# Two heads ahead in relative attention, one opening block, paired plain scores and joined norms in a four-layer network

**Trace summary.** The page is one execution under the profiler, slowest core; times in us unless marked ns, Lnnn a source line. Parts: engine busy times, 40 slices in busy tenths (PEclk is TensorE's granted clock), DMA queues, the critical chain, the costliest instruction groups (busy, mean ns, idle before and its releaser), DMA issues. The chain is left out here.

```text
span 373.6 us, 6549 instructions; the slowest of 8 cores (366.3 to 373.6 us)
## 1 busy us (share of the span) xinstructions
PE 330.9 (89%) x2418; PEld 284.7 (76%) x2418; DVE 190.3 (51%) x592; ACT 152.1 (41%) x312; POOL 63.8 (17%) x79
## 2 busy tenths in 40 slices
PE   1697979978799799999989989998989998899986
PEld 1697649658799677689989977887879986876664
DVE  1767216134655299866652131667552148366056
ACT  3031841543261556243254434654153534204623
POOL 0112871811159200110100010000000020200010
PEclk9999998999899899999999999999999999976899
DMA  6296000006820000036000004444000000000000
GB/s 107 76 306 172 2 0 3 1 3 216 266 111 1 0 2 0 2 133 207 0 2 4 0 2 116 144 143 138 26 1 2 3 0 3 0 0 2 0 2 15
DMA packets 9320, 20.61 MB, mean 55 GB/s; under 512 B 1060, under 2 KB 7368, under 8 KB 8648
## 3 DMA queue, kind: packets, MB, share of 16 engines
q1 hardware_dynamic: 9288, 20.19, 18.0%
HBM read 16.90 MB, written 3.28 MB: 54 GB/s over the span
## 5 line engine op out<-in xcount | busy, mean ns | idle before, releaser
L81 PE MATMUL psum<-w_columns 128*128 128x128 f32 x592 | 85.0, 296 | 0.3 <-PEq L385 0.3
L81 PEld LDWEIGHTS psum<-w_columns 128*128 128x128 f32 x592 | 77.8, 208 | 2.4 <-issue 1.2
L117 POOL TENSOR_TENSOR a_xn_inv<-a_xn_var,w_columns 128x1 f32<-128x1 f32 x6 | 3.4, 571 | 88.5 <-DVE a_xn_var L108 88.5
L998 ACT ACTIVATE m2a_hid<-psum,w_columns 128x256 f32<-128x256 f32 x32 | 12.4, 478 | 11.4 <-PE psum L39 11.4
L998 ACT ACTIVATE m2b_hid<-psum,w_columns 128x256 f32<-128x256 f32 x32 | 12.4, 478 | 11.4 <-PE psum L39 11.4
L957 PE MATMUL psum<-w_m_w,m2b_hid 128*128 128x128 f32 x128 | 15.8, 277 | 0.5 <-ACT m2b_hid L998 0.5
L957 PE MATMUL psum<-w_m_w,m2a_hid 128*128 128x128 f32 x128 | 15.8, 277 | 0.5 <-ACT m2a_hid L998 0.5
L957 PEld LDWEIGHTS psum<-w_m_w,m2b_hid 128*128 128x128 f32 x128 | 14.9, 192 | 0.9 <-ACT m2b_hid L998 0.7
L957 PEld LDWEIGHTS psum<-w_m_w,m2a_hid 128*128 128x128 f32 x128 | 14.9, 192 | 0.9 <-ACT m2a_hid L998 0.7
L1901 ACT ACTIVATE a_p<-a_p,a_nmax 128x256 f32<-128x256 f32 x16 | 8.0, 500 | 17.9 <-DVE a_nmax L1930 17.9
L1356 DVE TENSOR_TENSOR_SCAN a_clamped<-a_clamp_coef,a_bounds 128x512 f32<-128x512 f32 x12 | 14.3, 1199 | 0.0
(11 more groups left out here) (600 smaller groups left out, 815.0 us busy)
## 6 DMA issues: line engine op xcount, KB each, us to landing
a_scratch<-a_pos SPq DMA_DIRECT2D x8, 384.0 KB, 2.5
shared<-in_m_w SPq DMA_DIRECT2D x1, 2048.0 KB, 11.3
w_m_w<-in_m_w SPq DMA_DIRECT2D x1, 2048.0 KB
a_shifted<-a_scratch SPq DMA_DIRECT2D x8, 256.0 KB, 2.7
shared<-in_m_up SPq DMA_DIRECT2D x1, 1792.0 KB, 10.0
w_a_w<-in_a_w SPq DMA_DIRECT2D x1, 1536.0 KB, 14.7
w_a_w_rel<-in_a_w_rel SPq DMA_DIRECT2D x1, 1024.0 KB, 7.8
w_a_w<-in_m_pick SPq DMA_DIRECT2D x1, 896.0 KB, 12.1
```

Of the source, the lines that this page charges most:

```text
L81: nc.tensor.matmul(m.psum[:, bank, 0:P], m.ident, m.ones, start=True, stop=True)
L998: last = nc.scalar.activation(hid[:, e % 2, c * SEQ:(c + 1) * SEQ], ps_up(e)[:, c * SEQ:(c + 1) * SEQ], ACT.Gelu, bias=m.m2_b1[:, e * C + ...
```

**Timings so far.**

| what | value |
|---|---|
| median of 3 runs | 375.82 us (375.18 to 376.08) |
| profiled execution: time, span | 375.4 us, 373.6 us |
| spans of the other seven cores | 366.3 to 370.1 us |
| PE busy | 330.9 us (89%) |
| DVE busy | 190.3 us (51%) |
| ACT busy | 152.1 us (41%) |
| POOL busy | 63.8 us (17%) |
| mean granted TensorE clock, slowest core / fastest | 0.968 / 0.981 |

**Task.**

```python
x = x + 0.5 * ffn_ternary(layernorm(x))   # w1, w2: round(w / mean|w|) clipped to -1..1, scaled back
x = x + local_attn(global_latent_attn(layernorm(x)))
x = x + 0.5 * ffn_ternary(layernorm(x))
x = x + 0.5 * moe_gated(layernorm(x)); x = x + state_space(layernorm(x)); x = x + 0.5 * moe_gated(layernorm(x))
x = x + 0.5 * moe_gelu(layernorm(x));  x = x + relative_attn(layernorm(x)); x = x + 0.5 * moe_gelu(layernorm(x))
x = x + 0.5 * moe_common(layernorm(x)); x = x + full_attn(layernorm(x));    x = x + 0.5 * moe_common(layernorm(x))

# ffn_ternary: h = gelu(ln1(z) @ w1.T + b1); y = ln2(h) @ w2.T + b2, hidden 512
# relative_attn, 8 heads of 128: a = softmax((q*s + b1) @ k.T + relative_shift((q*s + b2) @ rel_k.T)); y += (a @ v) @ w_out
# full_attn, 16 heads of 8: a = softmax(q @ k.T / sqrt(8)); y = a @ v
```

**Modification.** The opening becomes one block, `first_ffn`: the two weights have load groups of their own, each has its own mean and scale, the input's norm waits for the constants alone, and squares move from VectorE to ScalarE. A norm's two tiles go through as one group (`TOGETHER`), except in the gated and gelu expert layers and wherever `APART` is given; the local attention's rms norm is grouped in the same way. In full attention the plain scores of heads 0 to 9 are issued in pairs that alternate between two row groups, those of heads 0 to 7 over four banks, with more `keep_warm` matmuls around them. In relative attention scores and the values' projection go two heads ahead, with three value buffers.

```diff
+TOGETHER, APART = ((0, 1),), ((0,), (1,))
+def make_norm(nc, m, ctx, tag, kinds, groups=TOGETHER):
...
+def norm_begin(nc, nm, group, src):
+    tiles = slice(group[0], group[-1] + 1)
+    for t in group:
+        nc.vector.bn_stats(nm.stats[:, t, :], src(t))
     nc.vector.drain()
-    nc.vector.bn_aggr(nm.mv[:, t, :], nm.stats[:, t, :])
+    for t in group:
+        nc.vector.bn_aggr(nm.mv[:, t, :], nm.stats[:, t, :])
     nc.vector.drain()
     for k, ((factor, term), _) in enumerate(nm.kinds):
-        last = nc.vector.tensor_scalar(nm.var[:, t, k:k + 1], nm.mv[:, t, 1:2], factor, term, ALU.mult, ALU.add)
+        last = nc.vector.tensor_scalar(nm.var[:, tiles, k], nm.mv[:, tiles, 1], factor, term, ALU.mult, ALU.add)
     last.then_inc(nm.var_ready, 1)
 def norm_power(nc, pool, m, nm):
-    n = len(nm.kinds)
-    for t in range(NT):
-        pool.wait_ge(nm.var_ready, t + 1)
-        nc.gpsimd.tensor_tensor(nm.inv[:, t, :], nm.var[:, t, :], m.neg_half[:, 0:n], ALU.pow).then_inc(nm.inv_ready, 1)
-def norm_end(nc, dve, nm, t, src):
-    dve.wait_ge(nm.inv_ready, t + 1)
-    for k, (_, dst) in enumerate(nm.kinds):
-        nc.vector.tensor_scalar(tile(dst, t), src, nm.mv[:, t, 0:1], nm.inv[:, t, k:k + 1], ALU.subtract, ALU.mult)
+    for g, group in enumerate(nm.groups):
+        tiles, n = slice(group[0], group[-1] + 1), len(nm.kinds) * len(group)
+        flat = lambda v: v.rearrange("p t k -> p (t k)")
+        pool.wait_ge(nm.var_ready, g + 1)
+        nc.gpsimd.tensor_tensor(flat(nm.inv[:, tiles, :]), flat(nm.var[:, tiles, :]), m.neg_half[:, 0:n], ALU.pow).then_inc(nm.inv_ready, 1)
+def norm_end(nc, dve, nm, src):
+    for g, group in enumerate(nm.groups):
+        dve.wait_ge(nm.inv_ready, g + 1)
+        for k, (_, dst) in enumerate(nm.kinds):
+            for t in group:
+                nc.vector.tensor_scalar(tile(dst, t), src(t), nm.mv[:, t, 0:1], nm.inv[:, t, k:k + 1], ALU.subtract, ALU.mult)
 def residual_norm(nc, dve, m, nm, update):
-    for t in range(NT):
-        update(t)
-        if nm is not None:
-            nc.vector.drain()
-            norm_begin(nc, nm, t, tile(m.X, t))
-    if nm is not None:
-        for t in range(NT):
-            norm_end(nc, dve, nm, t, tile(m.X, t))
+    for group in (nm.groups if nm else TOGETHER):
+        for t in group:
+            update(t)
+        if nm:
+            nc.vector.drain()
+            norm_begin(nc, nm, group, lambda t: tile(m.X, t))
+    if nm:
+        norm_end(nc, dve, nm, lambda t: tile(m.X, t))
...
+def first_ffn(nc, m, tag, kinds, spare, loads):
+    HID, C = 512, 4
     open_stage(m)
+    spare = spare(nc, m)
     with ExitStack() as ctx:
+        sb = lambda name, shape: ctx.enter_context(nc.sbuf_tensor(f"{tag}_{name}", shape, F32))
+        sem = lambda name: signal(nc, m, f"{tag}_{name}")
+        hT = sb("hT", [P, SEQ])
+        hid, sq = sb("hid", [P, C, SEQ]), sb("sq", [P, C, SEQ])
+        wq, part, ones = sb("wq", [P, 512]), sb("part", [P, 2]), sb("all_ones", [P, P])
+        xb, xc, centred = sb("xb", [P, NT * D]), sb("xc", [P, NT * D]), sb("centred", [P, NT * D])
+        neg_mean, mean_sq, var2, inv2 = (sb(k, [P, NT]) for k in ("neg_mean", "mean_sq", "var2", "inv2"))
+        nm, xn = make_norm(nc, m, ctx, f"{tag}_in", [(TWICE, m.Z)]), make_norm(nc, m, ctx, f"{tag}_xn", kinds)
+        z_ready, turned, hT_ready, w1_ready, h_ready, hid_ready, squared, sq_ready = (
+            sem(k) for k in ("z_ready", "turned", "hT_ready", "w1_ready", "h_ready", "hid_ready", "squared", "sq_ready"))
+        part_ready, total_ready = [sem(f"part{j}_ready") for j in range(2)], [sem(f"total{j}_ready") for j in range(2)]
+        w2_scaled, sums_ready, const_ready, xb_ready, y_ready, var2_ready, inv2_ready, ones_ready = (
+            sem(k) for k in ("w2_scaled", "sums_ready", "const_ready", "xb_ready", "y_ready", "var2_ready", "inv2_ready", "ones_ready"))
+        ps_total = [m.psum[:, 5, 0:1], m.psum[:, 7, 0:1]]
+        ps_xT = m.psum[:, 0, 0:SEQ]
+        ps_h = lambda c: m.psum[:, 1 + c, 0:SEQ]
+        ps_y = m.psum[:, 5, 0:NT * (D + 1)].rearrange("p (t f) -> p t f", t=NT)
+        ps_sq = m.psum[:, 6, 0:NT]
+        ps_sums, ps_const = m.psum[:, 7, 0:D], m.psum[:, 4, 0:D]
+        w2b = m.ternary_w2[:, :].rearrange("p (c d) -> p c d", c=C)
         block = ctx.enter_context(nc.Block())
         @block.sync
         def _(sp):
             m.issue_loads(sp)
+            loads(sp)
+        @block.tensor
+        def _(pe):
+            def total(j):
+                pe.wait_ge(part_ready[j], 1)
+                nc.tensor.matmul(ps_total[j], ones[:, :], part[:, j:j + 1], start=True, stop=True).then_inc(total_ready[j], 1)
+            pe.wait_ge(ones_ready, 1)
+            total(0)
+            pe.wait_ge(m.loaded["const"], m.total["const"])
+            pe.wait_ge(z_ready, NT)
+            for t in range(NT):
+                last = nc.tensor.transpose(ps_xT[:, t * P:(t + 1) * P], tile(m.Z, t), m.ident)
+            last.then_inc(turned, 1)
+            total(1)
+            keep_warm(nc, m, 6, 10)
+            pe.wait_ge(hT_ready, 1)
+            pe.wait_ge(w1_ready, 1)
+            for c in range(C):
+                nc.tensor.matmul(ps_h(c), m.f0_w1[:, c * P:(c + 1) * P], hT[:, :], start=True, stop=True).then_inc(h_ready, 1)
+            spare.tensor(pe)
+            keep_warm(nc, m, 6, 6)
+            for c in range(C):
+                pe.wait_ge(hid_ready, c + 1)
+                pe.wait_ge(w2_scaled, c + 1)
+                for t in range(NT):
+                    nc.tensor.matmul(ps_y[:, t, :], hid[:, c, t * P:(t + 1) * P], m.w2g[:, c, :], start=(c == 0 and t == 0),
+                                     stop=(c == C - 1), skip_group_check=True)
+            pe.wait_ge(sq_ready, 1)
+            for t in range(NT):
+                last = nc.tensor.matmul(ps_sq[:, t:t + 1], sq[:, 0, t * P:(t + 1) * P], ones[:, 0:1], start=(t == 0), stop=(t == NT - 1),
+                                        skip_group_check=True)
+            last.then_inc(y_ready, 1)
+            for out, w, done in ((ps_sums, m.w2g[:, :, 0:D], sums_ready), (ps_const, w2b, const_ready)):
+                for c in range(C):
+                    last = nc.tensor.matmul(out, ones[:, :], w[:, c, :], start=(c == 0), stop=(c == C - 1))
+                last.then_inc(done, 1)
+            keep_warm(nc, m, 1, 18)
+        @block.scalar
+        def _(act):
+            nc.scalar.preload_act_table(ACT.Gelu)
+            act.wait_ge(m.loaded["f0_w2"], m.total["f0_w2"])
+            nc.scalar.activation(m.ternary_w2[:, :], m.f0_w2, ACT.Abs, accum_out=part[:, 1:2]).then_inc(part_ready[1], 1)
+            act.wait_ge(turned, 1)
+            nc.scalar.activation(hT[:, :], ps_xT, ACT.Identity, bias=m.f0_ln1_b, scale=m.f0_ln1_g).then_inc(hT_ready, 1)
+            for c in range(C):
+                act.wait_ge(h_ready, c + 1)
+                nc.scalar.activation(hid[:, c, :], ps_h(c), ACT.Gelu, bias=m.f0_b1[:, c:c + 1]).then_inc(hid_ready, 1)
+            for c in range(C):
+                act.wait_ge(hid_ready, c + 1)
+                nc.scalar.activation(sq[:, c, :], hid[:, c, :], ACT.Square).then_inc(squared, 1)
+            spare.scalar(act)
+            next_table(nc, m)
         @block.vector
         def _(dve):
+            scale = m.ternary_scale
+            def scales(j):
+                dve.wait_ge(total_ready[j], 1)
+                nc.vector.tensor_scalar(scale[:, 1, j:j + 1], ps_total[j], 1.0 / (512 * D), 1e-5, ALU.mult, ALU.max)
+                nc.vector.drain()
+                nc.vector.reciprocal(scale[:, 0, j:j + 1], scale[:, 1, j:j + 1])
+                nc.vector.drain()
+                nc.vector.reciprocal(scale[:, 1, j:j + 1], scale[:, 0, j:j + 1])
+                nc.vector.drain()
+            nc.vector.memset(ones[:, :], 1.0).then_inc(ones_ready, 1)
+            nc.vector.memset(m.w2g[:, :, D:D + 1], 1.0)
             dve.wait_ge(m.loaded["x"], m.total["x"])
+            norm_begin(nc, nm, nm.groups[0], lambda t: tile(m.X, t))
+            dve.wait_ge(m.loaded["f0_w1"], m.total["f0_w1"])
+            nc.vector.tensor_reduce(part[:, 0:1], m.f0_w1, AX.X, ALU.add, apply_absolute_value=True).then_inc(part_ready[0], 1)
+            scales(0)
+            ternary(nc, m, 0, m.f0_w1, wq[:, :], pieces=1)
+            dve.wait_ge(nm.inv_ready, 1)
             for t in range(NT):
+                nc.vector.tensor_scalar(tile(m.Z, t), tile(m.X, t), nm.mv[:, t, 0:1], nm.inv[:, t, 0:1], ALU.subtract,
+                                        ALU.mult).then_inc(z_ready, 1)
+            ternary(nc, m, 0, m.f0_w1, wq[:, :], first=1).then_inc(w1_ready, 1)
+            scales(1)
+            ternary(nc, m, 1, m.f0_w2, wq[:, :])
+            nc.vector.drain()
+            for c in range(C):
+                nc.vector.tensor_scalar(m.w2g[:, c, 0:D], m.f0_w2[:, c * D:(c + 1) * D], m.f0_ln2_g[:, c:c + 1], 0.5, ALU.mult, ALU.mult)
```

(172 more changed lines are left out.)

56 lines of the change are left out of this document (3 added, 53 removed).

**Effect.** The edit saved 2.5% of the run time.

The kernel takes 366.07 us (median; 364.37 to 366.75) against 375.72 us before: a ratio of 0.975, 95% interval 0.972 to 0.979, so 9.65 us less. Some executions of any of these kernels fall into a slower state in which one die shows a lower clock; times and ratios in this document are of the other executions. The profiled execution's spans are 356.1 to 362.6 us over the cores, against 366.3 to 373.6 us.

What follows compares the result with a forecast made beforehand. The prediction held that what bounds the kernel differs by stage. Savings of 5.2 (opening), 4.2 (full attention), 1.2 (norms) and 0 (relative attention) sum to 10.6 us: 375.8 - 10.6 = 365.2 us, range 361.5 to 369.5.

Steps and rivals of the forecast that it cites:

- Opening, forecast 5.2 us: First block up to the second layer's moments: weight lands 1.5 us sooner, block boundary goes, moments near 20.4; 5.2 us saved.
- Full attention, forecast 4.2 us: Plain scores of full attention: paired heads in four banks let maxima run without gaps, turn near 334 us; 4.2 us saved.
- Norms in one group, forecast 1.2 us: Some six transitions between stages: one power fewer and fewer drains, 0.2 us each; 1.2 us saved.
- Relative attention, forecast 0: Relative attention: TensorE busy 38.03 of 40 us, no matmul removed, order cannot shorten the middle; later positions, earlier scores cancel: 0.
- The feared other side: Half-clock keep-warm matmuls delay both turns, half-clock stretch moves into second expert layers: all given back, 377 us; slower: chance 0.02.

**Why the prediction was right in its sum and wrong in three of its steps.**

The forecast was 365.2 us (361.5 to 369.5); 366.07 us was measured. The main cause of the 9.65 us is the one-block opening: with it almost alone the kernel took 367.0 us against 375.0 us before, by the ratio about 7 us less (3.6 to 10.1), of which the opening stage itself is 4.3 us by its median (3.5 us with the whole change, by the same code) and about 1.4 us is clock in full attention, whose code was that of before. The second is the form of the plain scores in full attention: with single heads put back the kernel took 369.7 us, 3.6 us more than with the change (by the stage's median, 38.6 to 32.9 us, it gained more than the opening, mostly by clock). Relative attention gave 2 us back: its stage grew from 52.4 to 54.4 us, and with its old order put back the kernel took 363.3 us, 2.8 us less than with the change.

- **Opening, forecast 5.2 us: the size held on the core it was read from, the wait was the wrong one.** First real matmuls were forecast near 14.2 us and came at 13.60, the moments near 20.4 and came at 20.00, and on core 0 the next stage began 5.5 us sooner (32.6 to 27.1). But the forecast took the landing of the weights, at 6.94 us, for what held the opening. Before, VectorE stood idle for another 2.89 us behind the input norm, which waited until 9.48 us for a bias row, and on all eight cores the next stage began 21.9 to 22.7 us after that norm's power, whether the row had landed at 6.86 or at 9.48 us. The change takes this wait away. How much of the gain is this and how much the one block, no run separates. Core 0 had the latest row; the median core gained 3.5 us. That core 0's gain was the one that counted in the profiled execution is partly luck: the row lands at a different time on each core, and in other executions of the kernel before another core was the slowest.
- **Full attention, forecast 4.2 us: near in size, wrong in its reasons.** The forecast put all the lateness of the turned shifted rows down to VectorE's waits for single-head scores and took the half clock in those rows as part of that. At full clock the stage fell only from 34.2 to 32.2 us. The rest is clock: with single heads 11 of 32 profiled cores fell to half clock 10 to 12 us into the stage, and they took 39.7 to 42.3 us; with pairs none of 32 did, and the worst took 35.2 us. With pairs but the old counts of keep-warm matmuls around them no such early fall came either and the stage took 31.7 us at full clock; with single heads but the new counts it came on two of eight cores and the kernel took 371.1 us. So the form of the scores did it, pairs in four banks against single heads in two (these two were not tried apart), and the added keep-warm matmuls cost 0.5 us at full clock with no benefit shown. A later half-clock stretch remains with pairs: 15 of the 32 cores had one, worth 1 to 3 us. How many cores fall is also chance: the same single-head code had a half-clock stretch on three of eight cores in one kernel and on all eight in another.
- **The pair itself.** Two matmuls of one head took 0.50 us, and so did the four of a pair, so a pair costs TensorE what one head did. The Trainium skill, TensorE: Matmul & The Clock Gate, section "Why this matters for your kernels", says that matmuls with few rows run concurrently when each stands in its own row group; the trace agrees. It does so for two single heads too, when nothing stands between them: 0.51 us together.
- **Norms in one group, forecast 1.2 us: held, about 1.4 us.** Grouped moments took the second ternary layer from 12.4 to 12.0 us and the grouped closing norm to 11.8; with the closing norms grouped, the local attention, state space and second gated stages shrank by about 0.3 us each.
- **Relative attention, forecast 0: wrong, it lost 2 us.** The failed step is that TensorE, busy 38.03 of 40 us, would stay so whatever the order. The prediction counted its work and not what covers VectorE between two of its steps. VectorE copies the projected values and then divides the weights, 1.2 us together, before TensorE can turn them. Before, the value product and the scores, 1.8 us of TensorE's work, stood between the projection and the turn. With the scores moved ahead of the projection only the value product (0.9 us) was left between, TensorE waited, and a head took 5.40 us instead of 4.79. With only the projection and the scores swapped, still two heads ahead, a head took 4.79 us and the stage 51.4 us. With relative attention put back as a whole it took 52.0 us, so being two heads ahead is worth about 0.6 us of the stage's median once the order is right; in the kernel's time no gain by it was seen.
- **The feared other side did not come.** It was that keep-warm matmuls at half clock would hold up both turns and that a half-clock stretch would move into the second expert layers. The ten keep-warm matmuls of the opening did run at half clock (4.61 us), as counted. In full attention no core with the changed kernel ran at half clock before the turn, and the second expert layers took 32.9 and 13.4 us as before.

Set side by side, the slowest core of before (core 0, 373.6 us) and that of after (core 7, 362.6 us) differ by 11.0 us: 5.8 in the opening, 4.9 in full attention, 2.3 the other way in relative attention, and 2.7 in the stages between, of which about 1.4 us is the norms by their medians and the rest clock (core 0 had half-clock stretches in the gated and state-space stages, core 7 had none there). So in this pair the 2.3 us lost in relative attention were in part made up by clock in stages that the forecast did not speak of, and half of full attention's gain was clock as well. The sum came out near, but partly by luck; it was not right in every term.

**What to carry to other kernels.**

In a staggered loop, an order that keeps the same work on the busiest engine can still slow it down: for each value that another engine hands back, count the work left between the request and its use, here 1.8 us before and 0.9 us after, against the 1.2 us that the other engine has queued in between. Before a wait is taken for the one that binds a stage, look at it on every core: here the stage's end moved with the landing of a bias row (6.86 to 9.48 us) and not with that of the weights. Before a gap is put down to a wait, look at the same stretch on a core with another granted clock; half of the gain forecast in full attention was clock. And where the slowest core sets the time, compare the worst cores of a stage, not its median: single heads had the better median in one run (34.1 us, against 35.1 us with pairs in another) and the worse kernel (369.7 against 365.7 us).

**What was not expected of the hardware.**

TensorE fell to half clock without having been idle. Before, on core 3, it had last waited until 321.34 us, was busy 4.00 us of the 4 us in which the fall came, at a granted clock of 0.92, and then stood at 0.50, the lower of its levels of 1.2 and 2.4 GHz (busy time by stretch: PE, PEld, DVE, ACT, POOL, PEclk, DMA, GB/s):

```profile
324.70:328.70 4.00, 4.00 (x21) 2.87 (x21) 3.13 (x5) 0.00 (x0) 0.00 (x0) 0.92 0.00 0
328.70:332.70 4.00, 4.00 (x15) 2.88 (x15) 1.75 (x4) 0.00 (x0) 0.00 (x0) 0.50 0.00 0
```

With pairs TensorE was less busy at that point of the stage, 3.52 of 4 us on core 7, and stayed at full clock:

```profile
322.10:326.10 4.00, 3.52 (x28) 2.87 (x29) 4.00 (x7) 0.00 (x0) 0.00 (x0) 1.00 0.00 0
```

Yet the busy time alone does not tell the cores apart. Core 1 of before was as busy at the same point, with the same program, and did not fall:

```profile
327.09:331.09 4.00, 4.00 (x22) 2.92 (x22) 3.12 (x5) 0.00 (x0) 0.00 (x0) 1.00 0.00 0
```

The Trainium skill, TensorE: Matmul & The Clock Gate, section "HAM oscillation — how this bites in real kernels", ties the fall of the clock to idle gaps between matmuls; here the fall came in a stretch without one, and the measurement decides. Why single-head scores, of 32 rows each with keep-warm matmuls between them, bring it on and pairs do not, and why only some of the cores fall, was not settled.
